# First chunk-staging step of the next batch placed inside the loop body, before the second feed-forward products, with a new layout of the shared memory

### What is the reference?

```python
def step(S, inp):                       # L0_attn, one token
    S = S * exp(g)
    for i in range(3):
        S = S + b_i * k_i (v_i - k_i S)
    return S, q S
o = rms(o) * rms_weight * silu(x @ Wg) @ Wo
x = layernorm(x + attn(x)); x = layernorm(x + xattn(x, ctx))
hidden = x @ W1 + b1                                      # feed-forward
imag = w_imag * sin(theta + hidden * 0.1)
q = hidden + (cos(theta) * w_real + sin(theta) * w_imag) * imag * 0.1
x = layernorm(x + relu(q) @ W2 + b2)
```

### Which lines change?

`chunks` takes the list of its steps. Step -3 of batch b+1 moves to the end of the loop body of batch b, and the loop begins with step -2. On TensorE the second feed-forward products are issued inside step -3, between the key dot products of the first and the second half of the heads; the third layer norm on VectorE goes before the last transposition of that step, and its power on GpSimd before that step's cast. ScalarE takes the silu of the first keys and queries after two of the four feed-forward evacuations. The silu of the first values stays behind the loop edge, ahead of step -2. To let both live at once, tiles move: the convolution's partial products and the new x go to `state_all`, the feed-forward's rounding buffer too (one pair of tiles instead of four), sine and activation are done in place, the feed-forward products accumulate in banks 1 and 0 instead of 2 and 1, the gates use banks 4, 3, 6, 7, the decay segments 5, 4, 6, 7, and the sums of beta are copied by ScalarE from bank 3 instead of by VectorE from bank 0.

```diff
-        tap = lay([(POOL_TILES, T)] * (CONV - 1), at)
-        x_new, = lay([(TT, D)], at)
+        tap = lay([(POOL_TILES, T)] * (CONV - 1), [state_all, 0])
+        x_new, = lay([(TT, D)], [state_all, 3 * H * P])
...
-        rnd = desk[:, 5120:5120 + FT * T].rearrange("p (f t) -> p f t", t=T)
+        arg = desk[:, FT * T:2 * FT * T].rearrange("p (f t) -> p f t", t=T)
+        rnd, = lay([(2, T)], [state_all, 3 * H * P + TT * D])
...
+        FIRST_STEP, LATER_STEPS = (-SLOTS,), range(1 - SLOTS, CH)
+        GATE_BANKS = (4, 3, 6, 7)
+        SEG_BANKS = (5, 4, 6, 7)
# gpsimd
                     if stage:
+                        if c == -SLOTS and mid:
+                            mid()
                         first_power(q)
...
-                pool.wait_ge(s["x3_v"], 2 * b + 2)
...
-                norm_root(b, 2)
+                    chunks(b + 1, FIRST_STEP, lambda: norm_root(b, 2))
# scalar
+                A(beta_s[:], bank[3][0:L, 4 * CH * H:5 * CH * H], ACT.Copy).then_inc(s["beta_s_a"], 1)
...
                 evacuate(0)
                 evacuate(1)
+                if more:
+                    stage_kq(b + 1, 0)
                 sine(0)
...
-                tail_ffn(b)
+                tail_ffn(b, more)
                 decays(b + 1)
-                stage_kq(b + 1, 0)
+                act.wait_ge(s["x2b_p"], 2 * b + 2)
+                chunks(b + 1, FIRST_STEP)
                 part(b + 1, EARLY)
...
-                stage_v(0)
-                for c in range(-3, CH):
+                for c in steps:
+                    if c == 1 - SLOTS:
+                        act.wait_ge(s["conv_v"], (PARTS - 1) * b + PARTS)
+                        act.wait_ge(s["add_p"], ADDS * (PARTS - 1) * (b + 1))
+                        stage_v(0)
# tensor
                     if stage:
+                        if c == -SLOTS and mid:
+                            mid()
                         dots(q, 1)
...
-                pe.wait_ge(s["beta_s_v"], b + 1)
-                pe.wait_ge(s["eseg_a"], 4 * b + 4)
-                pe.wait_ge(s["gsum_a"], 2 * b + 2)
-                pe.wait_ge(s["wt_p"], b + 1)
-                for c in range(-3, CH):
+                for c in steps:
+                    if c == -SLOTS:
+                        pe.wait_ge(s["eseg_a"], 4 * b + 1)
+                        if mid:
+                            pe.wait_ge(s["hid_a"], 4 * b)
+                    if c == -1:
+                        pe.wait_ge(s["raw_a"], PARTS * BANKS * b + PARTS * BANKS)
+                        pe.wait_ge(s["wt_p"], b + 1)
                     step(c)
...
                 decays(b + 1)
-                tail_ffn_out(b, more)
+                chunks(b + 1, FIRST_STEP, lambda: tail_ffn_out(b, more))
                 part(b + 1, EARLY)
-                finish(b + 1)
...
             with pe.Fori(0, BATCHES - 1) as b:
-                chunks(b)
+                chunks(b, LATER_STEPS)
                 between(b, True)
# vector
                     if stage:
+                        if c == -SLOTS and mid:
+                            mid()
                         turned(q)
...
                 if more:
-                    decays(b + 1)
                     finish(b + 1)
-
+                    chunks(b + 1, FIRST_STEP, lambda: tail_last(b))
```

More of the change, by code:

```diff
@@ L149, in build @@
         X = lay([(H, P)] * 2, [x_both, 0]) + [X2]
-        at = [x_both, 0]
-        tap = lay([(POOL_TILES, T)] * (CONV - 1), at)
-        x_new, = lay([(TT, D)], at)
+        tap = lay([(POOL_TILES, T)] * (CONV - 1), [state_all, 0])
+        x_new, = lay([(TT, D)], [state_all, 3 * H * P])
         at = [state_all, 0]
@@ L166, in build @@
         at = [space, 0]
-        x1, x1b, x2, x2b, yln = lay([(TT, D)] * 5, at)
-        x1T, x2T = lay([(KC, T)] * 2, at)
-        qTx, kTx = lay([(XG, T), (XG, SK + 1)], at)
+        x1, x1b, x2 = lay([(TT, D)] * 3, at)
+        x1T, qTx = lay([(KC, T), (XG, T)], at)
         aoT = qTx
+        x2T, = lay([(KC, T)], at)
+        at = [space, 3 * H * P + H * L]
+        kTx, = lay([(XG, SK + 1)], at)
         vx, = lay([(D + DK,)], at, SK)
         ctxT, = lay([(KC, SK)], at)
+        x2b, yln = lay([(TT, D)] * 2, [space, 4 * H * P + H * L])
         x3 = sb("x3", [P, TT, D])
@@ L187, in build @@
         hid = desk[:, 0:FT * T].rearrange("p (f t) -> p f t", t=T)
-        arg = desk[:, 2560:2560 + FT * T].rearrange("p (f t) -> p f t", t=T)
-        rnd = desk[:, 5120:5120 + FT * T].rearrange("p (f t) -> p f t", t=T)
+        arg = desk[:, FT * T:2 * FT * T].rearrange("p (f t) -> p f t", t=T)
+        rnd, = lay([(2, T)], [state_all, 3 * H * P + TT * D])
         stat = sb("stat", [P, 2, ROWS])
@@ L196, in build @@
         names = """const pad_v x_in res_in ctx_in w_in0 w_in1 setup_p setup_a setup_v
-            xT_ps xT ab_ps zdec_v eb_a ab_used gate_v beta_v gtab_p gsum_ps eseg_ps gsum_a beta_s_v eseg_a
+            xT_ps xT ab_ps zdec_v eb_a ab_used gate_v beta_v gtab_p eseg_ps gsum_a beta_s_a eseg_a
             proj_ps raw_a prod_a tap_v conv_v add_p
@@ L322, in part, with chunks @@
                 pool.tensor_tensor(o, o, tap[1], ALU.add).then_inc(s["add_p"], 1)
-            def chunks(b):
+            def chunks(b, steps, mid=None):
                 def squares(q):
@@ L335, in decays @@
                         pool.wait_ge(s["x_v"], 2 * (CH * b + q))
+                    else:
+                        pool.wait_ge(s["eseg_a"], 4 * b + 4)
+                        one = ones[0:BLK, 0:BLK].unsqueeze(1).to_broadcast([BLK, H, BLK])
+                        pool.tensor_tensor(wt[0:BLK, 0], one, one, ALU.subtract).then_inc(s["wt_p"], 1)
                     es = e_seg[:, H * q:H * q + H, :]
@@ L411, in step @@
                         key_roots(q)
-                pool.wait_ge(s["eseg_a"], 4 * b + 4)
-                pool.wait_ge(s["x3_v"], 2 * b + 2)
-                one = ones[0:BLK, 0:BLK].unsqueeze(1).to_broadcast([BLK, H, BLK])
-                pool.tensor_tensor(wt[0:BLK, 0], one, one, ALU.subtract).then_inc(s["wt_p"], 1)
-                for c in range(-3, CH):
+                for c in steps:
                     step(c)
@@ L447, in between @@
                     part(b + 1, EARLY - 1)
-                norm_root(b, 2)
+                    chunks(b + 1, FIRST_STEP, lambda: norm_root(b, 2))
+                else:
+                    norm_root(b, 2)
             start(0)
@@ L452, in _ @@
                 part(0, n)
+            chunks(0, FIRST_STEP)
             with pool.Fori(0, BATCHES - 1) as b:
-                chunks(b)
+                chunks(b, LATER_STEPS)
                 between(b, True)
-            chunks(BATCHES - 1)
+            chunks(BATCHES - 1, LATER_STEPS)
             between(BATCHES - 1, False)
@@ L485, in part @@
                     if not first(b):
-                        act.wait_ge(s["act_v"], 4 * b)
+                        act.wait_ge(s["x3_ps"], 2 * b)
                     for q in range(BANKS):
                         act.wait_ge(s["proj_ps"], PARTS * BANKS * b + BANKS * n + q + 1)
-                        A(gate[:, 2 * q:2 * q + 2, :], bank[4 + q][:].rearrange("p (j t) -> p j t", t=T), ACT.Silu).then_inc(s["raw_a"], 1)
+                        A(gate[:, 2 * q:2 * q + 2, :], bank[GATE_BANKS[q]][:].rearrange("p (j t) -> p j t", t=T), ACT.Silu).then_inc(s["raw_a"], 1)
                 else:
@@ L514, in decays @@
             def decays(b):
-                act.wait_ge(s["gsum_ps"], b + 1)
+                act.wait_ge(s["norm_ps"], (CH + 1) * b + 1)
                 A(e_in[:].rearrange("p a c -> p (a c)"), bank[3][:, 0:2 * CH * H], ACT.Exp).then_inc(s["gsum_a"], 1)
                 A(e_out[:], bank[3][0:L, 2 * CH * H:3 * CH * H], ACT.Exp).then_inc(s["gsum_a"], 1)
+                A(beta_s[:], bank[3][0:L, 4 * CH * H:5 * CH * H], ACT.Copy).then_inc(s["beta_s_a"], 1)
                 for q in range(4):
                     act.wait_ge(s["eseg_ps"], 4 * b + q + 1)
-                    A(e_seg[:, 16 * q:16 * q + 16, :].rearrange("s c t -> s (c t)"), bank[4 + q][0:L, :], ACT.Exp).then_inc(s["eseg_a"], 1)
+                    A(e_seg[:, 16 * q:16 * q + 16, :].rearrange("s c t -> s (c t)"), bank[SEG_BANKS[q]][0:L, :], ACT.Exp).then_inc(s["eseg_a"], 1)
             def stage_kq(b, q, parts=range(NHH + 1)):
@@ L531, in stage_kq, with chunks @@
                       ACT.Silu).then_inc(s["silu_a"], 1)
-            def chunks(b):
+            def chunks(b, steps):
                 def stage_v(k):
@@ L662, in step @@
                         first_turned(q)
-                act.wait_ge(s["conv_v"], (PARTS - 1) * b + PARTS)
-                act.wait_ge(s["add_p"], ADDS * (PARTS - 1) * (b + 1))
-                stage_v(0)
-                for c in range(-3, CH):
+                for c in steps:
[3 more added lines that the diff above has]
+                        stage_v(0)
                     step(c)
@@ L713, in tail_x2, with tail_ffn @@
```

(72 more changed lines are left out.)

### Where does the old version spend its time?

The page is one execution under the profiler, slowest core; times in us unless marked ns, Lnnn a source line. Parts: engine busy times, 40 slices in busy tenths (PEclk is TensorE's granted clock), DMA queues, the critical chain, the costliest instruction groups (busy, mean ns, idle before and its releaser), DMA issues.

```text
span 4912.2 us, 168825 instructions
## 1 busy us (share of the span) xinstructions
PE 4223.9 (86%) x67680; PEld 3636.1 (74%) x67680; DVE 3362.9 (68%) x9446; ACT 2804.1 (57%) x7524; POOL 2066.6 (42%) x2135
## 2 busy tenths in 40 slices
PE   6988979889798887988879888898888988889896
PEld 5877768677687776877768777687776867778685
DVE  5776767757677576776757767567675676756774
ACT  4655646556465564665646555465555655556563
POOL 3634435353353533525334353343533436244360
PEclk8998979889798897988979888798887988889888
DMA  3010110201102011020110201102011020110100
GB/s 114 12 64 25 39 57 12 72 16 39 57 12 72 16 41 56 14 70 17 47 49 15 73 13 47 49 14 80 6 47 49 14 83 3 47 50 23 65 4 20
DMA packets 42316, 197.17 MB, mean 40 GB/s; under 512 B 5744, under 2 KB 20352, under 8 KB 20864
## 3 DMA queue, kind: packets, MB, share of 16 engines
q1 hardware_dynamic: 37120, 181.31, 11.0%
q10 hardware_dynamic: 4352, 4.20, 0.3%
HBM read 181.29 MB, written 4.19 MB: 38 GB/s over the span
## 4 chain that ended last, share of the span: by engine, by line
PE 63%; issue 17%; DVE 8%; ACT 6%; POOL 5%; DMA 0%; SPq 0%; POOLq 0%; DVEq 0%; ACTq 0%
PE bank L838 11%; PE bank L922 6%; PE bank L1015 5%; PE bank L1023 5%; PE bank L1062 4%; PE bank L956 4%; PE bank L1044 3%; PE bank L1054 2%; PE bank L874 2%; PE bank L1035 2%; PE bank L904 2%; PE bank L995 2%; ACT x_both L509 2%; DVE co L1362 1%; PE bank L998 1%
## 5 line engine op out<-in xcount | busy, mean ns | idle before, releaser
L838 PE MATMUL bank<-xT,w_part 128*128 128x256 f32 x4096 | 1021.2, 411 | 58.0 <-DVE co L1362 55.5
L838 PEld LDWEIGHTS bank<-xT,w_part 128*128 128x128 f32 x4096 | 842.4, 208 | 208.5 <-DVE co L1362 70.2
L1362 DVE SCALAR_TENSOR_TENSOR co<-bank,conv_w,co 128x253 f32<-128x253 f32 (+2 forms) x2016 | 796.5, 470 | 47.3 <-ACT co L497 47.2
L497 ACT ACTIVATE co<-bank,conv_w 128x256 f32<-128x256 f32 x896 | 366.1, 483 | 476.9 <-PE bank L838 476.5
L318 POOL TENSOR_TENSOR x_both<-x_both 128x512 f32<-128x512 f32 x112 | 142.1, 1269 | 842.9 <-ACT x_both L509 842.9
L956 PE MATMUL bank<-desk 32*32 32x64 f16 (+1 forms) x15360 | 278.5, 192 | 159.5 <-POOL desk L347 57.2
L565 ACT ACTIVATE desk<-bank 96x256 f16<-96x256 f32 x512 | 193.5, 378 | 383.1 <-PE bank L956 380.9
L922 PE MATMUL bank<-space 128*96 128x128 f32 x1536 | 276.6, 338 | 119.6 <-issue 78.1
L956 PEld LDWEIGHTS bank<-desk 32*32 32x32 f16 x15360 | 201.5, 96 | 238.4 <-issue 208.8
L1450 DVE STREAM_TRANSPOSE desk<-desk 96x256 f16<-96x256 f16 x512 | 223.2, 436 | 182.7 <-ACT desk L565 175.7
L922 PEld LDWEIGHTS bank<-space 128*96 128x96 f32 x1536 | 233.7, 208 | 134.7 <-issue 89.6
(11 more groups left out here) (247 smaller groups left out, 10469.3 us busy)
## 6 DMA issues: line engine op xcount, KB each, us to landing
w_part<-in_w_parts SPq DMA_DIRECT2D x160, 1024.0 KB, 4.9
x_both<-in_x SPq DMA_DIRECT2D x16, 256.0 KB, 2.8
x_tok<-in_x SPq DMA_DIRECT2D x16, 256.0 KB, 2.8
out_x<-x ACTq DMA_DIRECT2D x16, 256.0 KB, 2.5
ctx_sb<-in_ctx SPq DMA_DIRECT2D x16, 77.0 KB
w_o<-in_w_o SPq DMA_DIRECT2D x1, 1024.0 KB, 4.9
xwq<-in_xwq SPq DMA_DIRECT2D x1, 512.0 KB, 6.0
xwk<-in_xwk SPq DMA_DIRECT2D x1, 512.0 KB, 6.5
```

Source lines behind the costliest of these rows:

```text
L497: ins = A(co[:, i, :], src[:, j, :], ACT.Copy, scale=conv_w[:, i, CONV - 1:CONV])
L838: ins = MM(bank[4 + q][:, T * j:T * j + T], w_part[e][:, k, o:o + DH], xT[:, k, :], start=(k == 0), stop=(k == KC - 1))
L1362: v.scalar_tensor_tensor(o, src[:, j, 0:T - late_by], conv_w[:, tile, k:k + 1], o, ALU.mult, ALU.add).then_inc(s["tap_v"], 1)
```

### What were the times without the change?

| | |
|---|---|
| time, median of 3 | 4916.47 us (4914.99 to 4925.26) |
| profiled execution, its own time | 4914.0 us |
| its span | 4912.2 us |
| PE busy | 4223.9 us (86%) |
| DVE busy | 3362.9 us (68%) |
| ACT busy | 2804.1 us (57%) |
| POOL busy | 2066.6 us (42%) |
| mean granted TensorE clock | 0.871 of full speed |

### Did it help?

Change in run time: -0.63%.

The changed kernel took 4885.3 us (median of 4, 4874.71 to 4888.99), the kernel before 4917.22 us beside it (4914.99 to 4925.26): ratio 0.9937, 95% interval 0.9909 to 0.9964, 0.6% faster. The forecast was 4931 us and slower.

A forecast was written before the change was run, and what follows sets the result against it. A chain of short operations between engines, not TensorE's load, was taken to set the pace at the batch edge. About +1 us at each of 15 edges, +15 us, gave 4931 us, slower by 0.3%, range 4888 to 4975.

The forecast's parts named there:

- A chain of short operations sets the pace at the edge: At the batch edge, short operations passing between engines, not TensorE's load, were said to set the pace; TensorE stands 5.15 us.
- the 11.7 us of step -3: Time of this step behind the loop edge, to the first power product; moving it gives nearly all back ahead of the edge.
- The loop edge costs ScalarE 3.24 us behind the gates: Between the gates' end near 708.5 us and the values' silu, the jump back was counted as 3.24 us on ScalarE.
- The strongest way to the other side: Loop edge overlaps gates, or clock returns a step earlier: 3 us saved per edge, 4872 us; chance 0.28 of over 0.2% faster.
- The decay exponentials start 3 us later: On ScalarE, the first silu before sine(0) plus a table load, 1.28 + 1.7 us, delay the exponentials TensorE's dots wait for.
- The values' silu now stands on the path: ScalarE's silu of the values, 1.26 us and hidden before, now comes ahead of the first power copy.
- 15 edges: Count of batch edges in the sum: about +1 us for each, +15 us in all.

### Why was the prediction wrong?

The main cause of the gain is that TensorE's loop edge, the jump back to the start of the loop body, is no longer exposed. In the kernel before, TensorE waited for ScalarE's last gate before it jumped back, and then stood 5.15 us at the edge shown (5.0 to 7.0 us over the 14 edges). The gates are the last of the products ahead of the jump, 7.07 us of them, and ScalarE evacuates them. The change moves that wait behind the edge, and the next product follows the last gate product after 0.21 us there (0 to 2.1 us over the 14). With that one wait moved in the kernel before, and nothing else, it was 1.2% faster (0.9881, 0.9864 to 0.9897). With that one wait put back in the changed kernel its gain was gone (ratio 1.0000, 0.9987 to 1.0014), though in the traces only a third of those 31 us lies in the stretch from the decay products to the second power product (two small TensorE stages before and behind the edge); the rest isn't accounted for. The step that the change is named after (step -3, which only stages the first chunk of 32 tokens) works against it: with it back behind the edge and all else as changed, the ratio is 0.9892 against 0.9937.

The traces have a passage that separates the two effects. Once, at the loop's exit, there is no jump. From the decay products to the second power product the kernel before takes 33.2 us there and the changed one 36.1: without a jump to hide, the change costs 2.9 us. With the jump they take 39.6 and 38.2 us: the jump costs 6.4 us before and 2.1 after. This passage of the kernel before:

```profile
4654.76 0.38 ACTq L745 DMA_DIRECT2D out_x<-x  x1
4655.38 1.28 ACT L537 ACTIVATE space<-co 128x256 f32<-128x256 f32 x3 [0.23 <-issue]
4655.63 1.08 PE L922 MATMUL bank<-space 128*96 128x128 f32 x8 [1.12 <-ACT desk L490]
```

ScalarE stands 0.23 us instead of 3.24, and TensorE 1.12 us, for the last gate, instead of 5.15. It is one passage in each trace, against 14 edges.

Point by point:

- *A chain of short operations sets the pace at the edge, and the 11.7 us of step -3, moved from behind the edge, are nearly all given back ahead of it*: right. The forecast put the second feed-forward products 9.8 us later, the last transposition at 704.5 us and the end of the gates at 708.5. The trace, less the 4.29 us by which its first feed-forward products start later (669.97 against 665.68), has 9.4 us (688.6), 704.3 and 708.1.
- *The loop edge costs ScalarE 3.24 us behind the gates*: this is the step that failed. The 3.24 us of idle were read as a fixed price after the last gate. Nearer to fixed is the time from the store, ScalarE's last instruction ahead of the jump, to the first instruction behind it: 3.64 us before and 3.82 after at this edge. In the kernel before TensorE paced the gates, and the store went out during the last of them; in the changed one all gate products were there, the store was issued 1.86 us before the last gate ended, and the idle was 1.96 us (1.73 to 1.96 over the 14 edges). That is 1.3 of the 1.9 us by which the first power copy came early: on the old time scale it ended at 712.3 instead of the forecast 714.2 us. The second power product came at 712.9 instead of 713.9 before: -1.0 us at this edge, -1.4 as a mean of 14, where +1 was forecast. With ScalarE made to wait for its last gate before the store, the stretch was 2.0 us longer and the gain was gone (1.0001, 0.9980 to 1.0023).
- *The strongest way to the other side, the edge overlapping the gates*: this is what happened. It had 3 us for each edge and a chance of 0.28; with it came TensorE's own overlap, which the forecast didn't price at all because ScalarE was taken to end last anyway.
- *The decay exponentials start 3 us later, for the silu ahead of the sines (1.7 us) and one more table load (1.28 us)*: the 3.0 us came true (17.4 instead of 14.4 us behind the first feed-forward products), but by luck. There is no additional load. Both traces have 130 of them, and three in this stretch (672.71, 680.07, 683.71 us before; 677.00, 687.36, 709.06 after): one load serves the silu and the sines. What filled its place was waiting: the sines waited 2.33 us for VectorE's operands instead of 0.83. The load, the silu and the first sine after:

```profile
677.00 1.28 ACT L540 ACT_TABLE_LOAD   x1
678.29 1.28 ACT L540 ACTIVATE space<-co 128x256 f32<-128x256 f32 x3
679.42 0.38 ACT L538 ACTIVATE space<-co 128x256 f32<-128x256 f32 x1
679.71 0.61 ACT L743 ACTIVATE desk<-desk 128x512 f32<-128x512 f32 x1
```

- *The values' silu now stands on the path*: right. Moved ahead of the edge with the silu table load, it gave back 1.4 us of the stretch.
- *15 edges*: there are 14 jumps and the passage without one. Together these 15 stretches account for 16.8 of the 26.3 us between the two spans (39.21 against 38.09 us as means). The other 9.5 us lie outside them and stay open. Between one stretch and the next the changed kernel takes 258.7 to 272.0 us from batch to batch, and the kernel before 260.4 to 267.7, so 9.5 us in all may be scatter. The clock doesn't explain them. TensorE's lower clock level was granted for 1269.9 us of the span before and 1249.4 us after, but that difference lies within the 15 stretches (260.8 against 240.1 us); outside them it is 1009.1 against 1009.3 us.

Where did the expected gain of the moved step go? TensorE has less idle behind the edge but 6.2 us more ahead of the dots, because ScalarE's decay exponentials come later, and the gates, the values' silu and the first power copy, which had been off the path or spread out, are strung on ScalarE behind the third layer norm.

One row of the kernel before could have warned of it: the window of the edge (columns: us, busy time of PE, PEld, DVE, ACT and POOL, granted clock, DMA share, GB/s).

```profile
695.00:700.00 5.00, 0.00 (x0) 0.00 (x0) 0.29 (x1) 1.76 (x4) 1.12 (x2) 1.00 0.20 62
```

TensorE does nothing for 5 us, and the other engines have only 0.29 to 1.76 us of work in it: no work of the program's fills the gap. Where there is no jump the gap is gone. It is a price of the jump, and the runs show that how much of it is paid depends on the waits ahead of the jump.

### What carries over to other kernels?

At the jump back of a hardware loop look at what each engine waits for last before it jumps: here a wait for another engine there exposed 5 to 7 us on TensorE, and the same wait placed behind the edge let the last products cover part or all of it. Before moving work across an edge, move the wait alone and time it: here one moved line gave 1.2%, and the large rearrangement that contained it gave 0.6%. And read an idle time ahead of an instruction back to the last thing that the engine's sequencer issued, not to the last thing that the engine finished.

### What did the runs show of the hardware?

The loop edge has a size of its own. On ScalarE the time from the store's issue to the first instruction behind the edge was 3.5 to 3.8 us at all 14 edges in five of the seven kernels run (the two compared and five variants); in the kernel before it was 3.62 to 4.94 us and, with TensorE's wait moved in it, 3.55 to 4.37. Where the loop is left without a jump it was 0.62 us in the kernel before. On TensorE the idle between the last gate product and the next product was 4.97 to 6.99 us over the 14 edges of the kernel before, with a wait for ScalarE's last gate ahead of the jump, and 5.99 to 6.45 us with that wait put back in the changed kernel. With the wait behind the edge it was 0.86 to 2.67 us (step -3 behind the edge), 1.03 to 4.90 us (the kernel before with the wait moved) and 0 to 2.14 us (the changed kernel). The same 7.07 us of gate products stood ahead of the jump in all of them, so what sets the remainder isn't shown.

The profile books all of it as "issue", and the instruction queues are at work around it; their lines of the DMA view of the kernel before, 690 to 700.2 us (packets, MB, share):

```profile
q14 instruction: 5, 0.04, 1.5%
q8 instruction: 2, 0.03, 1.2%
```

Such packets move all through the execution, 844 of them in 4912.2 us, under 2 in a stretch of this length. At each of the 14 edges of the kernel before and of the changed one, a packet of q14 starts 1.8 to 1.9 us after ScalarE's store. Where the loop is left without a jump, the kernel before has no instruction packet from 1 us before the store to 6 us after it.

The Trainium skill, page "Runtime: NRT & Kernel Launch", section "Instruction fetch mechanics", says that a taken branch whose target isn't in the engine's small instruction memory forces a fetch by DMA before execution goes on. The trace of the kernel before agrees in that instruction packets come with the jump and are missing without it; that they are what the engines wait for was not tested. The page gives no size for it; here the whole edge is about 3.5 us or more on ScalarE, from the store on.

Behind the 5.15 us gap of TensorE in the kernel before, the granted clock was 0.50 (1.2 GHz), and the first dots took 2.02 us. In the two kernels where the gap was 2.38 and 2.84 us the first dots took 1.11 us; the clock fell later in them, and the second dots took 2.02 us as well.
